# Second-order linear attention with an expert block: q and k held in SBUF as fp32, features and scores as 32-row matmul tiles

### What does this kernel compute?

```python
# x: (2048, 128); 16 heads, feature dim 16, value dim 64
q, k, v = heads(x @ Wq), heads(x @ Wk), heads(x @ Wv)
f = lambda t: concat([1, t / 16**0.25, vec(t t^T) / (sqrt(2) * 4)])   # 1 + 16 + 256 features
A = tril(f(q) @ f(k)^T)                       # per head
y = (A @ v) / (rowsum(A) + 1e-12)
x = layernorm(x + concat_heads(y) @ Wo)
xa = x @ P_w^T                                # routing: three routers, top 3 of 12, softmax
C1, C2, C3 = (topk_softmax(xa @ U^T, 3) for U in (U1, U2, U3))
h = gelu(sum_e C1[:, e] * (x @ W1[e]^T))
x = layernorm(x + sum_e C2[:, e] * (h @ W2[e]^T) + C3 @ b2)
```

### Which lines change?

What it does, in its parts:

- The projected q and k are no longer cut and stored. Each unit (128 channels of q or k, 512 rows) is copied from PSUM to SBUF in fp32; a k unit is copied twice, with the odd or the even heads of each 32-row block set to zero. Four units are projected at the start, the others one at a time inside the chunks.
- Features, the rest of the features and scores are each 16 fp32 matmuls that contract over 32 rows (two heads, one zeroed); four row groups write to four banks.
- The attention works on two halves of eight heads instead of four groups of four. The rest state is contracted over 64 rows for two heads at a time. It and the last two heads' state are computed for each chunk alone and added to `st` and `sx` in SBUF.
- ScalarE and VectorE take two banks in one instruction; `at` is masked in place. The turned x1 and router product of a chunk move into the next chunk. x1, its transpose and the routing weights are used where they were made, without copies. The expert weights are cut on GpSimd during the chunks.
- The order of the loads: constants and the k/v weights ahead of the long load of x, and `wo` right behind it.

```diff
-            hi = [part_tile(f"hi{b}") for b in range(2)]   # and mid, low, rem; q_st, k_st
...
+        qk = [sb(f"qk{b}", [P, 6, GRP]) for b in range(2)]
+        qf = [sb(f"qf{b}", [P, NH, P]) for b in range(2)]
-        sx = sb("sx", [P, NG, HPG, DE])
+        sx = sb("sx", [P, NG, 2, DE])
...
                 sp.dma_start(xT_all[:, 0:GRP], xT[:, 0:GRP]).then_inc(in_qk, 16)
-                sp.dma_start(xT_all[:, GRP:T], xT[:, GRP:T]).then_inc(in_xT, 16)
                 sp.dma_start(cst[:], consts).then_inc(in_cst, 16)
                 sp.dma_start(wkv_sb, wkv).then_inc(in_kv, 16)
+                sp.dma_start(xT_all[:, GRP:T], xT[:, GRP:T]).then_inc(in_xT, 16)
+                sp.dma_start(wo_sb[:], wo.rearrange("(t p) d -> p t d", p=P)).then_inc(in_wo, 16)
...
+                    for j in range(4):                      # query_features(n)
+                        for g in range(4):
+                            rows = slice(32 * g, 32 * g + 32)
+                            mm = nc.tensor.matmul(abcd[:, g, j * P:(j + 1) * P], form[rows, j % 2, 0:P], qk[b][rows, j // 2, cols],
+                                                  start=True, stop=True, skip_group_check=True)
...
+                            mm = nc.tensor.matmul(abcd[32 * j:32 * j + 32, g, 0:P], form[rows, j % 2, P:KFW], qk[b][rows, j // 2, cols],
+                                                  start=True, stop=True, skip_group_check=True)   # query_rest(n)
...
+                            mm = nc.tensor.matmul(abcd[:, g, j * P:(j + 1) * P], qk[b][rows, 2 + j, cols], qk[b][rows, j // 2, cols],
+                                                  start=True, stop=True, skip_group_check=True)   # scores(n)
...
+                def chunk(k):                                # TensorE
+                    n = k + 1
+                    attend(k, 0)
+                    query_features(n)
+                    grow_state(k, 0)
+                    attend(k, 1)
+                    turn_y(k, 0)
+                    grow_state(k, 1)
+                    pe.wait_ge(yt_ready, 2 * k + 1)
+                    query_rest(n)
+                    turn_y(k, 1)
+                    scores(n)
+                    project_y(k)
+                    if k:
+                        turn_x1(k - 1)
+                    if n < LAST:
+                        keys(n)
+                    for U in range(4, 4 * NGRP):
+                        if unit_chunk(U) == k and U != 5:
+                            project_unit(U, B)
+                    grow_delta(k)
+                    if k:
+                        route(k - 1)
+                    values(n, 0)
...
+                    values(n, 1)
...
+                def take_unit(U, src):                       # ScalarE
...
+                    if u < 2:
+                        nc.scalar.activation(qk[G % 2][:, u, :], src[:], ACT.Copy).then_inc(qk_ready, 1)
+                    else:
+                        for e in range(2):
+                            last = nc.scalar.activation(qk[G % 2][:, 2 * (u - 1) + e, :], src[:], ACT.Copy, scale=parity[e])
...
+                def add_delta(k):                            # VectorE
+                    dve.wait_ge(dl_done, k + 1)
+                    nc.vector.tensor_tensor(st[:, 14:16, 0:DE], DB[:, 0:2 * DE].rearrange("p (h e) -> p h e", e=DE),
+                                            st[:, 14:16, 0:DE], ALU.add)
+                    rest = DB[:, REST0:REST0 + NG * DE].rearrange("p (g e) -> p g e", e=DE)
+                    for e in range(2):
+                        last = nc.vector.scalar_tensor_tensor(out=sx[:, :, e, :], in0=rest, scalar=block[e], in1=sx[:, :, e, :],
+                                                              op0=ALU.mult, op1=ALU.add)
+                    last.then_inc(dl_ready, 1)
```

More of the change, by code:

```diff
@@ L54 @@
 KFW = P + 32
+ND = NF // NA - 1
 DE = DV + 1
@@ L70, with slot_head @@
 SENT = 3.0e38
+LAST = NCH - 1
+C_FORM, C_COL = 2 * P, 2 * P + 2 * KFW
+UNITS = ("q0", "q1", "k0", "k1")
+def slot_head(s):
+    d, p, gg, jj = s // 8, (s % 8) // 4, (s % 4) // 2, s % 2
+    return 4 * (2 * d + gg) + 2 * p + jj
 def shape_constants():
@@ L83, in shape_constants @@
                     bias[d * NA + i] = 1.0
[L84 to L88, removed]
+    c = np.zeros((P, C_COL + 8), np.float32)
     c[:, 0:P] = np.eye(P)
     c[:, P:2 * P] = np.triu(np.ones((P, P)))
[L91 to L97, removed]
+    for g in range(4):
+        for e in range(2):
+            rows = slice(32 * g + DK * e, 32 * g + DK * (e + 1))
+            c[rows, C_FORM + e * KFW:C_FORM + e * KFW + NF] = form
+            c[rows, C_COL + 4 + e] = 1.0
+        c[32 * g:32 * g + NX, C_COL + 1] = bias[P:NF]
+        c[32 * g:32 * g + 32, C_COL + 6 + g % 2] = 1.0
+    c[:, C_COL] = bias[0:P]
+    c[:, C_COL + 2] = 1.0
+    c[:, C_COL + 3] = EPS_LN
     sentinels = np.tile(-SENT / 2.0 ** np.arange(5, dtype=np.float32), (P, NR, 1)).astype(np.float32)
     return c, sentinels
[L102 to L118, removed]
 def block_kernel(nc, x, xT, wqk, wkv, wo, p_w, uT, w1T, w2T, b2, consts, sents, out):
-    parts_dram = nc.dram_tensor("qk_parts", [3, 2, NH * DK, T], BF16, kind="Internal").ap()
     with ExitStack() as ctx:
@@ L298, in _ @@
[L298 to L308, removed]
+                sp.dma_start(b2_sb[:], b2).then_inc(in_b2, 16)
@@ L309, in _ @@
                 sp.wait_ge(wkv_ready, 2)
                 sp.dma_start(w_raw[:], w1T).then_inc(in_w1, 16)
-                for it in range(NIT - 1):
-                    for b in range(2):
-                        sp.wait_ge(s_done, count(it, 2 * b + 2, NG, 0))
-                        load_pair(b, it * 2 + (2 + b))
-                def stage(it, k):
-                    sp.dma_start(xb[k % BODY][:], columns(x1T_all, it, k)).then_inc(xb_loaded[k % BODY], 16)
-                sp.wait_ge(w_lo_ready, 1)
@@ L543, in _ @@
-                for it in range(NIT - 1):
-                    for k in range(BODY):
-                        chunk(it, k)
-                for k in range(BODY - 1):
-                    chunk(NIT - 1, k)
-                def in_parts(dst, hi, lo, w_hi, w_lo, u):
-                    cols = slice(u * EU * D, (u + 1) * EU * D)
-                    nc.tensor.matmul(dst[:], hi[:], w_hi[:, cols], start=True, stop=False)
-                    nc.tensor.matmul(dst[:], hi[:], w_lo[:, cols], start=False, stop=False)
-                    return nc.tensor.matmul(dst[:], lo[:], w_hi[:, cols], start=False, stop=True)
@@ L589, in step_behind @@
-                def step_behind(it, k, left):
-                    if left >= 2:
-                        first(it, k + 2, (2, 0))
-                    if left >= 1:
-                        turn(it, k + 1)
-                    if left >= 2:
-                        first(it, k + 2, (1,))
-                    if left >= 1:
-                        second(it, k + 1)
-                last = (NIT - 1, BODY - 1)
-                for g in range(NG):
-                    attend(*last, g)
-                turn_y(*last, 0)
@@ L605, in _ @@
-                turn_y(*last, 1)
-                project_y(*last)
-                pe.wait_ge(w_hi_ready, 2)
-                pe.wait_ge(w_lo_ready, 2)
-                first(0, 0, (2, 0, 1))
-                turn_x1(*last)
-                first(0, 1, (2, 0))
-                route(*last)
-                first(0, 1, (1,))
-                pe.wait_ge(in_b2, 16)
-                pe.wait_ge(z_ready, NCH + 1)
-                turn(0, 0)
-                second(0, 0)
-                for it in range(NIT - 1):
-                    for k in range(BODY):
-                        step_behind(it, k, BODY)
@@ new lines, in _, with first @@
+                for U in range(4):
+                    project_unit(U, abcd[:, U])
+                query_features(0)
+                query_rest(0)
+                scores(0)
+                keys(0)
+                values(0, 0)
+                values(0, 1)
+                pe.wait_ge(in_routers, 16 * 3)
+                nc.tensor.matmul(DB[:, 0:NR * NE], pw_sb[:], uT_sb[:], start=True, stop=True).then_inc(rw_done, 1)
+                for k in range(LAST):
+                    chunk(k)
+                def first(k, units):
+                    pe.wait_ge(x1_hi_ready, k + 1)
+                    pe.wait_ge(x1_lo_ready, k + 1)
+                    for u in units:
+                        if k:
+                            if u == 2:
+                                pe.wait_ge(prod1_ready, k)
+                            else:
+                                pe.wait_ge(mixed1, k * DVE_E - (DVE_E - EU * (u + 1)))
+                        in_parts(bank[u][:], xb_hi[k % 2], xb_lo[k % 2], w1_hi, w1_lo,
+                                 slice(u * EU * D, (u + 1) * EU * D)).then_inc(l1_done, 1)
@@ new lines, in turn, with second @@
+                def turn(k):
+                    if k:
+                        pe.wait_ge(took, 3 * k)
+                    pe.wait_ge(h_ready, k + 1)
```

(308 more changed lines are left out.)

995 lines of the change are left out of this document (334 added, 661 removed).

### What did one profiled run look like?

One profiled execution on the slowest core, in us unless ns is written; L12 is line 12 of the kernel. 1 busy time (PEld: TensorE's weight loads), 2 busy tenths in 40 slices (PEclk: granted clock), 3 DMA queues, 4 the chain that ended last, 5 costly groups with the idle time before them and its releaser, 6 DMA issues.

```text
span 449.3 us, 12639 instructions
## 1 busy us (share of the span) xinstructions
PE 385.0 (86%) x4965; PEld 292.7 (65%) x4965; DVE 284.0 (63%) x1005; ACT 258.0 (57%) x620; POOL 188.2 (42%) x252
## 2 busy tenths in 40 slices
PE   5914949999899979999989998999998799899963
PEld 2302738778678767787767876877777566666642
DVE  1890514475465636656646564775764699999996
ACT  2634443557466555665655755677662666666672
POOL 6670403152340404405315041450542478877861
PEclk9955887999999989999989998999999699999996
DMA  5699996704801900760660190020000000000003
GB/s 199 210 170 116 214 323 94 73 1 55 91 1 27 115 5 4 84 60 1 81 65 1 29 116 1 21 78 4 1 4 0 19 12 14 13 12 7 1 1 93
DMA packets 40026, 27.16 MB, mean 60 GB/s; under 512 B 2644, under 2 KB 38688, under 8 KB 39968
## 3 DMA queue, kind: packets, MB, share of 16 engines
q1 hardware_dynamic: 39936, 26.36, 36.5%
q0 software_dynamic: 32, 0.01, 0.0%
HBM read 17.97 MB, written 7.34 MB: 56 GB/s over the span
## 4 chain that ended last, share of the span: by engine, by line
PE 64%; ACT 10%; SPq 8%; issue 7%; DVE 6%; DMA 4%; POOL 1%; DVEq 0%; ACTq 0%
PE bank L446 8%; PE bank L493 8%; PE bank L463 7%; PE bank L451 6%; PE bank L441 6%; PE bank L553 5%; ACT sx L695 5%; PE bank L555 4%; PE bank L554 4%; SPq L293 4%; PE bank L363 4%; PE bank L484 3%; PE bank L379 3%; SPq L286 3%; DMA wo_sb<-wo 2%
## 5 line engine op out<-in xcount | busy, mean ns | idle before, releaser
L664 ACT ACTIVATE qf<-bank,cst 128x512 f32<-128x512 f32 x64 | 43.6, 687 | 77.6 <-PE bank L363 77.6
L1201 POOL COPY x_all<-x1c 128x128 f32<-128x128 f32 x16 | 10.6, 662 | 177.6 <-DVE x1c L965 177.6
L925 DVE SCALAR_TENSOR_TENSOR at<-sq,cst 128x512 f32<-128x512 f32 x64 | 44.0, 711 | 54.3 <-ACT sq L677 54.3
L1196 POOL TENSOR_TENSOR kf<-k 128x2176 f32<-128x2176 f32 x16 | 68.4, 4277 | 18.6 <-DVE k L935 18.6
L446 PE MATMUL bank<-st,qf 128*64 128x66 f32 x1024 | 66.4, 228 | 0.0
L446 PEld LDWEIGHTS bank<-st,qf 128*64 128x64 f32 x1024 | 51.6, 137 | 21.6 <-issue 21.6
L451 PE MATMUL bank<-v,at 128*64 128x66 f32 x1024 | 63.2, 222 | 0.0
L677 ACT ACTIVATE sq<-bank,cst 128x512 f32<-128x512 f32 x64 | 44.7, 705 | 31.7 <-PE bank L379 31.7
L1070 DVE SCALAR_TENSOR_TENSOR acc<-bank,cw,acc 128x128 f32<-128x128 f32 x192 | 54.2, 339 | 0.1
L451 PEld LDWEIGHTS bank<-v,at 128*64 128x64 f32 x1024 | 51.7, 137 | 0.0
L493 PE MATMUL bank<-wo_sb,yT 128*128 128x128 f32 x256 | 36.1, 300 | 8.5 <-DMA wo_sb<-wo 6.8
(11 more groups left out here) (135 smaller groups left out, 864.1 us busy)
## 6 DMA issues: line engine op xcount, KB each, us to landing
q_st<-qk_parts SPq DMA_DIRECT2D x48, 128.0 KB, 5.3
k_st<-qk_parts SPq DMA_DIRECT2D x48, 128.0 KB, 8.7
qk_parts<-hi SPq DMA_DIRECT2D x8, 256.0 KB, 4.6
qk_parts<-mid SPq DMA_DIRECT2D x8, 256.0 KB, 4.7
qk_parts<-low SPq DMA_DIRECT2D x8, 256.0 KB, 5.5
xb<-x1T_all SPq DMA_DIRECT2D x16, 64.0 KB, 1.8
out<-x_all SPq DMA_DIRECT2D x4, 256.0 KB, 2.4
xT_all<-xT SPq DMA_DIRECT2D x1, 768.0 KB, 7.2
```

The lines of the kernel that those rows point to most:

```text
L664: nc.scalar.activation(qf[:, HPG * g:HPG * g + HPG, :], prep_bank[g % 3][:].rearrange("p (h n) -> p h n", h=HPG), ACT.Square, bias=main_bi ...
L925: nc.vector.scalar_tensor_tensor(out=at[:, heads, :], in0=sq[:, heads, :], scalar=1.0, in1=mask.unsqueeze(1).broadcast_to([P, HPG, P]), op ...
L1196: nc.gpsimd.tensor_tensor(out4, here, ahead, ALU.mult).then_inc(kp_ready, 1)
```

### What were the times without the change?

| | |
|---|---|
| median of three runs | 449.26 us |
| profiled execution / its span | 451.05 / 449.3 us |
| busy: PE, PEld, DVE, ACT, POOL | 385.0, 292.7, 284.0, 258.0, 188.2 us |
| PE busy from 0 to 68 us / granted clock from 30 to 40 us | 39.6 us / 0.50 |
| PE busy from 68 to 340 us (272 us) | 258 us |
| DVE busy from 370 to 430 us (60 us) | 59.1 us |
| through the queue of hardware DMA | 26.36 MB |

### What did the forecast say?

The prediction took a split, store and reload chain through DRAM to bound the start, then TensorE the chunks. From 449 us it took 38 for the start and 28 for the chunks, added 1 for constants: 384 us, range 362 to 410.

### Did it help?

New time over old: 1.0271, so slower.

The changed kernel takes 459.71 us (median of four runs, 457.41 to 460.53) against 448.44 us: 1.0271 times the time before, 95% interval 1.0219 to 1.0323. It is slower; 384 us was forecast. The profiled execution has a span of 458.5 us.

A forecast was written before the change was run, and what follows sets the result against it.

The forecast's parts named there:

- 38 us from the start: Before the second chunk's attention: removing the DRAM round trip starts it at about 37 us instead of 75.05.
- 28 us from 14 shorter chunks: In the chunks after the start: 2 us less in each of 14 chunks, 28 us in all.
- 1 us lost to larger constants: Added to the whole time: 1 us more for the larger constants.
- some 2 us from the experts: In the expert stage: a few small copies go, some 2 us less.
- chunks of 16 us: From one attention to the next: 16 us a chunk, after 0.9 us more projection and larger evictions.
- the wait for norm, copy and route: At a chunk's end: this wait goes because the route moves into the next chunk; part of 2 us less a chunk.
- The 32-row tiles: In features and scores: four row groups side by side, 0.9 us a block, so three fp32 blocks cost what bf16 cost.
- The feared serial run: 32-row tiles run one after the other: 126 us more over 15 chunks, about 510 us; slower in all 0.07.

### Why was the prediction wrong?

The prediction said 384 us: 38 us from the start, 28 us from 14 shorter chunks, 1 us lost to larger constants; it also named some 2 us from the experts, which its sum leaves out and which did not come (116.2 us before and after). The kernel got slower by 2.7%. The step that failed is the chunk: the 28 us stood on chunks of 16 us, and they took 20.77. For one part the sum had no term, and that is the main cause; for the other it booked a wait as gain that was no idle time of TensorE.

**The main cause: GpSimd's key products stop VectorE.** The change lets GpSimd start its two products of 2.4 us (128x1088 fp32) as soon as the next chunk's keys are copied, while VectorE still has the layer norm, the added state, the router's copy and the diagonal key features to do. Before, the products stood behind the norm and the router's copy. In the changed kernel the norm's 128x128 instruction began 0.6 us after the product and lasted 2.07 us, to 0.3 us after the product's end, in place of 0.35; the router's copy behind it came that much later, and the next attention, which writes the same bank, stood a further 1.7 us after the values were copied in ten chunks and 2.5 in three. With nothing changed but that GpSimd waits for the diagonal features, the norm and the two diagonal instructions (`kdiag` and `kf`) took 0.35, 0.44 and 0.44 us, the chunk 18.14 instead of 20.77 us, and the kernel 420.6 instead of 459.7 us, 6% under the kernel before. So the stop cost 39 us, more than the 11 us by which the kernel got slower: 34 in the chunks, 4 at the start, 2 in the last pass, less 1 later. Two partial cures agree: with the router's copy ahead of the norm 435.5 us, with the norm alone protected 439.8 us, and in each the cost reappeared further down VectorE's queue.

The Trainium skill, page "SBUF — State Buffer", section "Who interferes with whom", has this rule: VectorE and GpSimd share one pair of SBUF ports as an exclusive lock held for a whole instruction, and it bites a VectorE instruction in a 2-port mode or with two SBUF inputs while GpSimd reads SBUF; one with a single SBUF input outside those modes is free. The traces agree for `kdiag` and `kf` (two SBUF inputs, stopped, up to 2.35 us), the sum of the keys (one input, 0.42 us in all of these runs), the added state and the division of the attention's output (one input from PSUM, 0.28 and 0.69 us beside GpSimd as without it). The norm (one SBUF input, SBUF output, stopped, 2.07 us) fits if it runs in a 2-port mode, which no run here shows by itself.

**The clock took a part of it.** In seven of the 13 chunks after the change the first 3 to 4 us of the attention, in one over 5 us, ran at a granted clock of 0.50 to 0.63, mostly the lower level, 1.2 of 2.4 GHz. These are stretches of the changed kernel (start and end, length, busy us of PE, PEld, DVE, ACT and POOL, granted clock, DMA share, GB/s):

```profile
65.99:87.42 21.43, 18.74 (x375) 15.89 (x375) 11.98 (x33) 9.86 (x15) 7.59 (x7) 0.92 0.01 3
87.42:107.28 19.86, 17.17 (x375) 14.38 (x375) 11.90 (x33) 9.20 (x14) 7.59 (x7) 1.00 0.01 2
107.28:111.00 3.72, 3.72 (x66) 3.64 (x66) 2.72 (x13) 0.00 (x0) 3.56 (x5) 0.54 0.00 0
```

A chunk with the fall takes 21.4 us against 19.86, so by estimate about 11 of the 34 us in the chunks. Each fall came behind the wait at the chunk's end, where TensorE stood for 2.3 us or more, though not every such wait was followed by one. With the products after the diagonal features that stand was 0.6 us in ten chunks and 1.5 in three, and the 13 chunks ran at 1.00. The kernel before had falls too, in three of its 13 chunks, each behind a stand of 1.8 to 2.7 us.

**The chunk had no idle end to win.** The prediction took 2 us a chunk from the wait for norm, copy and route that the chain of the kernel before shows at the end of a chunk (3.7 us from residual to the next attention). That step failed. The chain shows what ended last, not that TensorE stood: in the kernel before, TensorE did the rest state, values and keys in that time. The timeline of TensorE there, and the busy times of that chunk in the order used above:

```profile
107.17 0.67 PE L473 MATMUL bank<-v,kf 128*32 128x66 f32 x32
...
108.97 0.33 PE L500 MATMUL bank<-cst,x1c 128*128 128x128 f32 x1
109.05 0.48 PE L388 MATMUL bank<-wkv_hi,x_hi 128*128 128x512 f32 x1
...
110.29 0.49 PE L505 MATMUL bank<-route_w,x1T 128*128 128x128 f32 x2 [0.30 <-ACT x1T L714]
...
93.53:110.78 17.25, 16.95 (x293) 13.59 (x293) 10.29 (x39) 10.83 (x23) 6.01 (x5) 1.00 0.16 26
```

It idled 0.30 us. TensorE was busy for 16.95 us of an undisturbed chunk before and for 17.17 after (16.3 in three late chunks without a projection), so the 16 us of the prediction were less than TensorE's own work. The average before, 18.53, was longer for stands of 1.1 to 2.7 us in the middle of five chunks, whose cause the trace does not name, for the falls of the clock and for a table load. With GpSimd held back the average is 18.14: 0.4 us won a chunk, not 2. With the routing weights moved as well, the 14 passes took 253.3 us against 258.1 before, 5 us won of the 28, which is most of why that kernel, at 413.4 us, still missed 384.

**The last pass.** The sum had no term for it. The routing weights of the first twelve chunks, with two table loads, moved onto the path of the last pass, where the kernel before had them in the two passes ahead of it: 26.17 us from attention to attention against 17.25, 2 us of it the stop. ScalarE's exponential stood 11.6 us for VectorE's shift in that pass, and TensorE 5.0 us for the features that ScalarE made behind it. With them made behind the loop, the pass takes 18.78 us and the kernel 6.6 us less (453.1 us); with GpSimd held back as well, 413.4 us, 7.8% under the kernel before.

**The start was right in kind, short in size**: 28.9 us for 38. The first attention began at 25.5 us instead of 21, and 4 us of the rest were the same stop in the first chunk: diagonal instructions of 2.17 and 2.34 us, and with GpSimd held back the second attention started at 42.25 us.

**The 32-row tiles were right.** The feared serial run did not happen: 32 instructions of features took 1.10 us and 32 of scores 1.17, against 1.98 us for 16 full-height ones, so 3.4 to 3.6 times the rate. With the 0.50 us of the rest features that is 2.8 us, what the bf16 blocks took before (four of 0.32, then 0.33 and 1.2 us of scores). The Trainium skill, page "TensorEngine Tiling (Array Packing)", section "Theoretical Speedup", gives up to four times for a side of 32; the trace comes close.

### What carries over to other kernels?

When work moves to GpSimd or starts earlier there, lay its stretch over VectorE's queue and look for SBUF-to-SBUF instructions under it, above all ahead of one that hands a PSUM bank to TensorE; a wait on GpSimd's side can be the cheapest cure. A single group whose mean grows fivefold with the same shape is the sign. And before a wait on the chain is booked as gain, look in the timeline whether the bounding engine was idle in it.

### What did the runs show of the hardware?

A stopped VectorE instruction is shown as busy, not as waiting: 2.07 us for 0.35 us of work. And the stop moves: when GpSimd waited for the norm alone, the norm fell from 2.07 to 0.35 us and `kf` rose from 0.45 to 2.35 us. There the products ran from 141.83 to 146.46 us, and `kf`, which began at 144.41 us inside the second one, ended 0.3 us after it. Of 32-row by 128-column fp32 tiles in four row groups, 32 instructions of 128 columns took 1.10 us.
